# Causal mask of a softmax attention: added by VectorE in the row-maximum instruction instead of by matmuls into PSUM

### Which function is being tuned?

```python
q = rms_norm(q, q_norm_w); k = rms_norm(k, k_norm_w); k_ctx = rms_norm(k_ctx, k_norm_w)
q = q * cos + rotate_half(q) * sin
k = k * cos + rotate_half(k) * sin
k_full = jnp.concatenate([k_ctx, k], axis=1)        # 256 context keys, then 256 own keys
causal = jnp.where(j > i, -jnp.inf, 0.0)
mask = jnp.concatenate([jnp.zeros((L, T)), causal], axis=1)
scores = jnp.einsum('blhd,bmhd->bhlm', q, k_full) * scale + mask
probs = jax.nn.softmax(scores, axis=-1)
out = jnp.einsum('bhlm,bmhd->blhd', probs, v_full)
return out.reshape(B, L, NUM_HEADS * HEAD_DIM) @ wo
```

### Which lines change?

The mask matmuls and their two operands in the matmul type are gone. A mask tile of 512 columns in SBUF holds zeros and, in its last 128 columns, the causal block. For each head of a score tile VectorE runs one tensor_tensor_reduce that reads the scores from PSUM, adds the mask from SBUF, writes the masked scores to the probability tile in SBUF and gives the row maximum; the pair of them, with a small memset ahead, stands where one reduction over both heads stood. ScalarE's exponential reads the masked scores from the probability tile and writes over them. The wait for the transposes of the turn before moves from ScalarE to VectorE.

```diff
-    ident_r, causal_r = t.sb("ident_r", [P, P], F32R), t.sb("causal_r", [P, P], F32R)
+    mask = t.sb("mask", [P, KB * P])
+    carrier = t.sb("carrier", [P, 2])
...
                     for k, (x, z) in enumerate(((0, 0), (0, 1), (1, 0))):
-                        if k == 2:
-
-                            pe.matmul(out[:, (kb - 1) * P:kb * P], ident_r[:, :], causal_r[:, :], start=False, stop=False)
                         mm = pe.matmul(out, qT[x][:, h, tt * P:tt * P + P], keysT[z][:, 0:kb, :].rearrange("p k c -> p (k c)"),
                                        start=(k == 0), stop=(k == 2))
...
-            pe.wait_ge(tables, 2)
...
-            act.copy(ident_r[:, :], ident[:, :]).then_inc(tables, 1)
-            act.copy(causal_r[:, :], causal[:, :]).then_inc(tables, 1)
+            act.copy(mask[:, (KB - 1) * P:KB * P], causal[:, :]).then_inc(tables, 1)
...
                 act.wait_ge(lk["bias"], 4 * n + u + 1)
-                if not first:
-                    act.wait_ge(full["pT"], 4 * (n - 1) + u + 1)
                 for j in range(2):
                     h = 2 * (u % 2) + j
-                    ins = act.activation(probs[:, u, j, 0:kb * P], s_area[u][:, j * 512:j * 512 + kb * P], ACT.Exp,
+                    ins = act.activation(probs[:, u, j, 0:kb * P], probs[:, u, j, 0:kb * P], ACT.Exp,
                                          bias=n_bias[:, u, j:j + 1], scale=q_scale[:, u // 2, h:h + 1],
                                          accum_out=p_sum[:, u, j:j + 1])
...
+            pool.memset(mask[:, 0:(KB - 1) * P], 0.0)
...
-            def row_max(u, n):
+            def row_max(u, n, first):
+
                 kb = keys_of(u // 2)
+                if not first:
+                    dve.wait_ge(full["pT"], 4 * (n - 1) + u + 1)
                 dve.wait_ge(full["s"], 4 * n + u + 1)
-                dve.tensor_reduce(s_max[:, u, :], s_area[u][:, :].rearrange("p (j c) -> p j c", j=2)[:, :, 0:kb * P], AX.X, ALU.max)\
-                   .then_inc(lk["max"], 1)
+                dve.memset(carrier[:, :], 0.0)
+                for j in range(2):
+                    ins = dve.tensor_tensor_reduce(out=probs[:, u, j, 0:kb * P], in0=s_area[u][:, j * 512:j * 512 + kb * P],
+                                                   in1=mask[:, (KB - kb) * P:KB * P], scale=1.0, scalar=-3.0e38,
+                                                   op0=ALU.add, op1=ALU.max, accum_out=s_max[:, u, j:j + 1])
+                ins.then_inc(lk["max"], 1)
                 dve.wait_ge(lk["max"], 4 * n + u + 1)
                 dve.wait_ge(lk["scq"], 2 * n + 2)
```

More of the change, by code:

```diff
@@ L1550, in _ @@
             dve.wait_ge(rope_w, 1)
+            dve.wait_ge(init_done, 1)
+            dve.wait_ge(tables, 1)
             def lo_of(dst_pair, ps_ap, hi_sem, k, out_sem):
@@ L1637, in turn @@
                     weight_lo("wo", 4 * g + 4)
-                row_max(0, n)
-                row_max(1, n)
-                row_max(2, n)
+                row_max(0, n, first)
+                row_max(1, n, first)
+                row_max(2, n, first)
                 invert(0, n)
                 normalise(0, n)
-                row_max(3, n)
+                row_max(3, n, first)
                 invert(1, n)
```

### What did one profiled run look like?

How to read it: one execution, slowest core, us unless ns; L and a number is a source line. 1 busy time by engine, 2 the same in 40 slices (tenths; PEclk the granted TensorE clock), 3 DMA queues, 4 the chain that set the end, 5 groups by cost and what they waited for, 6 DMA issues and landing times. The chain is left out here.

```text
span 1983.8 us, 30568 instructions
## 1 busy us (share of the span) xinstructions
PE 1748.9 (88%) x10244; PEld 1383.1 (70%) x10244; DVE 1326.9 (67%) x2293; ACT 1043.2 (53%) x2096; POOL 831.5 (42%) x869
## 2 busy tenths in 40 slices
PE   7999996799669999889999989999899999848987
PEld 7999995455357777777777777777777777724443
DVE  4345554799547676776676776766866766549995
ACT  5654452567445455564454554555655545436664
POOL 2111110355364344454443443444444434137786
PEclk9999997899879999999999999999999999979999
DMA  8644773332251121131211231211112111051111
GB/s 313 249 168 174 289 306 120 142 106 92 101 180 54 42 85 42 54 138 43 72 55 42 75 117 45 82 42 63 64 43 75 53 42 63 24 211 64 63 54 48
DMA packets 94168, 203.00 MB, mean 102 GB/s; under 512 B 8352, under 2 KB 42272, under 8 KB 89760
## 3 DMA queue, kind: packets, MB, share of 16 engines
q1 hardware_dynamic: 94112, 202.28, 28.7%
HBM read 157.30 MB, written 44.96 MB: 102 GB/s over the span
## 5 line engine op out<-in xcount | busy, mean ns | idle before, releaser
L1470 POOL TENSOR_TENSOR c_q_a<-c_q_raw,c_q_cos 128x512 f32<-128x512 f32 x64 | 88.4, 1382 | 317.0 <-ACT c_q_raw L1356 316.8
L1489 POOL TENSOR_TENSOR c_k_sse<-c_k_ss,c_consts 128x2 f32<-128x2 f32 x64 | 12.6, 197 | 301.5 <-DVE c_k_ss L1560 301.5
L1601 DVE TENSOR_SCALAR c_probs<-c_probs,c_p_inv 128x384 f32<-128x384 f32 (+1 forms) x256 | 107.7, 474 | 2.3
L1590 DVE SCALAR_TENSOR_TENSOR c_n_bias<-c_s_max,c_q_scale 128x2 f32<-128x2 f32 x128 | 85.9, 671 | 4.4
L1476 POOL TENSOR_TENSOR c_q_rows<-c_q_a,c_q_b 128x512 f32<-128x512 f32 x64 | 83.0, 1296 | 5.0
L930 POOL TENSOR_TENSOR d_h<-d_gate,d_up 128x1024 f32<-128x1024 f32 x32 | 75.6, 2362 | 22.1 <-DVE d_up L1001 21.5
L1386 ACT ACTIVATE c_sq_k<-c_B 128x256 f32<-128x256 f32 x64 | 24.8, 387 | 111.8 <-PE c_B L63 111.8
L1425 ACT CAST c_keysT_hi<-c_C 128x512 fp32r<-128x512 f32 x32 | 18.8, 587 | 121.5 <-PE c_C L1297 121.5
L1417 ACT CAST c_qT_hi<-c_D 128x512 fp32r<-128x512 f32 x64 | 34.5, 590 | 88.1 <-PE c_D L1239 88.1
L1585 DVE TENSOR_REDUCE c_s_max<-c_A 128x2 f32<-128x768 f32 x32 | 30.6, 957 | 72.1 <-PE c_A L1252 71.9
L1365 ACT ACTIVATE c_sq<-c_q_raw 128x128 f32<-128x128 f32 x256 | 77.4, 324 | 1.0
(11 more groups left out here) (330 smaller groups left out, 6466.4 us busy)
## 6 DMA issues: line engine op xcount, KB each, us to landing
a_ffn_raw<-in_ffn_w SPq DMA_DIRECT2D x8, 3072.0 KB, 17.3
a_ffn_raw<-in_ffn_w SPq DMA_DIRECT2D x8, 2496.0 KB, 10.8
c_raw_xn<-xnT SPq DMA_DIRECT2D x64, 256.0 KB, 4.4
c_raw_ctx<-in_ctxT SPq DMA_DIRECT2D x32, 512.0 KB, 3.3
c_x_res<-xw SPq DMA_DIRECT2D x32, 512.0 KB, 3.8
xw<-c_y SPq DMA_DIRECT2D x32, 512.0 KB, 2.8
ffn_ternary<-a_ffn_out SPq DMA_DIRECT2D x4, 1536.0 KB, 15.6
ffn_ternary<-a_ffn_out SPq DMA_DIRECT2D x4, 1248.0 KB, 8.6
```

What stands on the lines that cost most here:

```text
L1470: pool.tensor_tensor(q_a[:, :, :], rows, cos_w, ALU.mult)
L1590: dve.scalar_tensor_tensor(out=n_bias[:, u, :], in0=s_max[:, u, :], scalar=-1.0, in1=q_scale[:, u // 2, 2 * pr:2 * pr + 2], op0=ALU.mult, ...
L1601: ins = dve.tensor_scalar(row, row, p_inv[:, u, j:j + 1], None, ALU.mult)
```

### What were the times without the change?

| what | value |
|---|---|
| median of 3 runs | 1985.51 us (1985.13 to 1986.04) |
| profiled execution, span | 1983.8 us |
| TensorE matmul busy | 1748.9 us (88%) |
| VectorE busy | 1326.9 us (67%) |
| ScalarE busy | 1043.2 us (53%) |
| GpSimd busy | 831.5 us (42%) |
| granted TensorE clock, mean | 0.971 |
| one inner turn, 990 to 1026 us | 36.00 us, of it TensorE 33.10, VectorE 24.62, ScalarE 18.84, GpSimd 16.11 us busy |
| VectorE memset of 128x1, elsewhere in the kernel | 59 ns |

### What did the forecast say?

An inner attention turn (36.0 us) was taken as bound by VectorE's gapless stretch after the scores, with the third bias waiting for GpSimd. About +0.3 us a turn, times 32, gave +10 us: 1995 us, range 1983 to 2013.

### Faster or slower?

The kernel now needs 0.62% more time.

The changed kernel takes 1997.44 us (median of 4 runs, 1995.33 to 1999.70) against 1985.32 us: a ratio of 1.0062, 95% interval 1.0048 to 1.0076, so about 12 us slower. The profiled execution has a span of 1997.9 us and a mean granted TensorE clock of 0.962.

The account below looks back on a forecast made before the run.

Parts of the forecast that it names:

- its main term: VectorE's and ScalarE's added work in an inner attention turn: about +0.3 us a turn, times 32: +10 us.
- the time saved on TensorE: Two mask matmuls gone ahead of the first row maximum: about 0.2 us a turn, expected to be lost.
- the loss of 1 us a turn: If the new VectorE instruction also waits for GpSimd's operations, a turn loses 1 us and more; time passes 2015 us.
- the same wait hides the added work of the first three row maxima: The third bias's wait for GpSimd was to hide VectorE's added work, about 0.2 to 0.4 us per row maximum.
- the fourth row maximum and the exponentials add 0.3 us a turn: Row maximum by two passes plus memset +0.2 us; accumulator writes maybe 0.1 us; exponentials from SBUF 0 to 0.1 us.
- that surcharge: ScalarE's exponentials reading SBUF instead of PSUM: 0 to 0.1 us a turn, an estimate that no row prices.

### Why the time came out as forecast, and where the reasons were off

The change made the kernel 12 us slower, 1997.4 us against 1985.3 us. **About 9 of the 12 us come from TensorE's clock and about 3 from VectorE's longer row maximum.** Some 6 of the 9 us lie in eight inner turns, where the clock fell because TensorE, with the mask matmuls gone, stood idle longer; the other 3 lie in two turns that load new weights, and why it fell there is not shown. The prediction had 10 us, all of it from VectorE and ScalarE. That the number was near is luck: its main term was three times too large, the larger cause was missing, and the two errors nearly cancelled.

*That the time saved on TensorE would not arrive: right.* Two mask matmuls stand ahead of the first row maximum, and without them it started 1.06 us instead of 1.27 us behind ScalarE's copy of the queries. But with only the matmuls taken away (mask left out) an undisturbed turn went from 36.00 us to no less than 35.95 us. The lead of 0.2 us was lost where the prediction put it: the small instruction that forms the softmax bias from two SBUF operands waits for the GpSimd operation then running. In that run the first bias of a turn lasted 0.63 us instead of 0.43 us. In the changed kernel the third bias ended at 1036.07 us where GpSimd's operation ended at 1036.04 us. With that GpSimd operation moved to a later place the third bias fell from 1.10 to 0.16 us, a turn from 36.11 to 35.15 us, and the kernel took 1957.2 us (one run). The Trainium skill says in "SBUF — State Buffer", section "Who interferes with whom", that a VectorE instruction with two SBUF inputs contends with a GpSimd instruction that reads SBUF, and one with at most one SBUF input, outside its two-port modes, does not. The runs agree on both: the bias lasted 1.10 us beside GpSimd and 0.16 us without it, and the new instruction, with scores from PSUM and only the mask from SBUF, took 0.68 us beside GpSimd and 0.69 us alone. So the loss of 1 us a turn that the prediction feared on its far side did not come.

*That the same wait hides the added work of the first three row maxima: right.* These stand ahead of the third bias, which ended with GpSimd's operation before and after, 7.14 and 7.15 us behind the start of the query copy that sets GpSimd going.

*That the fourth row maximum and the exponentials add 0.3 us a turn: the mis-sized term.* The runs show 0.10 to 0.11 us: an undisturbed turn (an inner one in which the clock stays full) grew from 36.00 to 36.11 us, and to 36.10 us with the mask matmuls kept beside the new instruction, which shows the price of the new instruction and of the exponentials out of SBUF together. The prediction added the durations of two passes (2 x 0.69 us), a memset and accumulator reads. But from start to start a pass takes 0.61 us, the memset lies within a pass, and the accumulator reads are largely hidden: 1.34 us from the first pass to the bias against 1.25 us. The exponentials out of SBUF take 0.81 us instead of 0.78 us for 512 columns, yet the last reciprocal still starts 1.78 us after the last bias ends, as before; that surcharge did not reach the path. In all about 3.4 us (31 x 0.11), a third of what was forecast.

*What was missing: TensorE's clock.* The mask matmuls filled time in which TensorE would otherwise wait for the probabilities. Without them its idle time around the first transposes grew from 1.17 to 2.03 us a turn. In eight inner turns the granted clock then fell from 1.00 to 0.50, between 0.1 us before and 0.7 us after the end of that idle time. The Trainium skill names these two levels, 2.4 and 1.2 GHz, in "TensorE: Matmul & The Clock Gate", section "Part 1: The HAM clock gate (the "warmup" mystery)". In the turn looked at closely the eight transposes behind the fall took 1.91 us instead of 1.09 us and VectorE waited 0.71 us for them; an inner turn with such a dip took about 36.8 us instead of 36.11 us. Two further dips fell into turns that load a group's new weights, and cost about 3 us together. Before the change the clock stayed at 1.00 through the whole of the stage's inner part. The mean granted clock over whole executions agrees: it was 0.962 to 0.965 in four of the changed kernel, and 0.968 to 0.973 in 22 of the kernel before and in ten of the changed kernel with the mask matmuls put back.

Three kernels show that for the inner turns this is cause and not company. With the mask matmuls put back and everything else of the change kept, idle time was 1.31 us, no inner turn had a dip, and the kernel took 1989.0 us, 0.31% above the kernel before instead of 0.62%. With eight matmuls of no use put into the idle time instead, idle time was 0.59 + 0.30 us, all inner turns again took 36.1 us, and the attention stage was 5.0 us shorter than after the change (5.5 us with the masks). With only the matmuls removed and VectorE's work as before, idle time was 0.58 + 1.34 us, dips appeared in four inner turns, and the kernel took 1.0018 times the time of before (1.0007 to 1.0028). So removing work from TensorE made the kernel slower by itself.

What stays open: why eight inner turns had a dip and sixteen with the same idle time had none. With the masks kept and with the filler (the eight matmuls of no use) two and three dips remained in the turns that change weights, where the profiled execution of the kernel before had none. Three of those turns have a longer wait of TensorE for the keys (2.3 us), in the kernel before as well; what tips them was not tried. The kernel with the filler came to 1.0041 of the time before (1.0026 to 1.0055), which does not stand clear of the changed kernel's 1.0062 (1.0048 to 1.0076): that the filler helps rests on the stage of one profiled execution and on the mean granted clock, 0.966 to 0.971 in its six executions.

### What carries over to other kernels?

Before taking work from an engine that the busy column shows as the fullest, look at what that engine does with the time: here TensorE was 88% busy, but the turn was paced by VectorE and GpSimd, and the freed time became idle time that lowered TensorE's clock. Price a chain of short instructions by start-to-start times, not by adding durations. Where a small instruction lasts many times its own time, see whose end it shares; moving that other operation was worth 0.96 us a turn, several times anything that the mask could give.

### What was not expected of the hardware?

- Two idle stretches of 0.59 and 1.44 us with 0.85 us of transposes between them were followed, in some turns and not in others of the same shape, by a granted clock of 0.50; a single one of 1.17 or 1.31 us was not, in any inner turn.
- The fused add-and-maximum instruction over 512 columns with PSUM and SBUF inputs took 0.69 us, start to start 0.61 us, no more than a plain two-input `tensor_tensor` of that size (0.69 us), with an accumulator read of 0.08 us behind it.
